# Channel attentions: both sides' parts are sent to DRAM together, and the stacks of tile t+2 are issued between the two transfers of tile t's maxima

## The edit

`store_and_stack` is cut in two. `store` issues the stores of both sides, one after the other, without waiting for the first to land or for its stack. `stack` waits for the stores and for a free set of stacks, and issues the twelve reads. For tiles 0 and 1 it follows the store at once. For tile t+2 it is issued between the transfer of tile t's maxima out to DRAM and their transfer in; the wait for the way out comes behind the twelve issues. No transfer is added or removed, and nothing changes on the other engines.

```diff
--- before.py
+++ after.py
@@ -492,13 +492,17 @@
 
 
 
-    def store_and_stack(self, e, t):
+    def store(self, e, t):
+        s = self.s
+        for side in range(2):
+            e.wait_ge(s.split, 8 * t + 4 * (side + 1))
+            e.dma_start(self.parts_dram[side, t].rearrange("a p d -> p a d"), self.parts[t % 2][side]
+                        ).then_inc(self.out_sems(t % 2)[side], DMA)
+
+    def stack(self, e, t):
         s, i = self.s, t % N_STACK
         for side in range(2):
-            out = self.out_sems(t % 2)[side]
-            e.wait_ge(s.split, 8 * t + 4 * (side + 1))
-            e.dma_start(self.parts_dram[side, t].rearrange("a p d -> p a d"), self.parts[t % 2][side]).then_inc(out, DMA)
-            e.wait_ge(out, DMA * (t // 2 + 1))
+            e.wait_ge(self.out_sems(t % 2)[side], DMA * (t // 2 + 1))
             if t < N_STACK:
                 e.wait_ge((s.q_set, s.k_set)[side], t + 1)
             else:
@@ -508,23 +512,31 @@
                             self.parts_dram[side, t, part].rearrange("(j i) d -> i j d", i=HD8)
                             ).then_inc(self.stack_sem(t), DMA)
 
-    def bounce_maxima(self, e, t):
-        s = self.s
-        e.wait_ge(s.side_read, self.use["maxima", t, 1] + 1)
+    def maxima_out(self, e, t):
+        e.wait_ge(self.s.side_read, self.use["maxima", t, 1] + 1)
         e.dma_start(self.max_dram[t].rearrange("a (r q) -> r a q", q=P), self.nmax_t[t % 2]
                     ).then_inc(self.max_out_sem(t), DMA)
+
+    def maxima_in(self, e, t):
         e.wait_ge(self.max_out_sem(t), DMA * (t // 2 + 1))
         e.dma_start(self.stacks[t % N_STACK][0][MAX_ROW:MAX_ROW + 3].rearrange("a j d -> a (j d)"), self.max_dram[t]
                     ).then_inc(self.max_in_sem(t), DMA)
 
     def sync(self, e):
+
+
         self.begin_sync(e)
         for g in STEPS:
             for kind, t, phase in self.table[g]:
                 if kind == "load" and phase == self.store_phase:
-                    self.store_and_stack(e, t)
+                    self.store(e, t)
+                    if t < 2:
+                        self.stack(e, t)
                 elif kind == "maxima" and phase == 1:
-                    self.bounce_maxima(e, t)
+                    self.maxima_out(e, t)
+                    if t + 2 < NT:
+                        self.stack(e, t + 2)
+                    self.maxima_in(e, t)
 
 
 class Stage0(ChannelAttention):
```

## The program it belongs to

```python
def _L0_xattn_ref(q, k, v, gamma):          # stage 0 of the kernel
    h = 8; dq = Dq // h                      # Dq = 64 rows, 8 per head
    qh = q.reshape(B, h, dq, Lq); kh = k.reshape(B, h, dq, Lk); vh = v.reshape(B, h, dv, Lk)
    qk = jnp.einsum('bhdq,bhdl->bhql', qh, kh) * scale
    sm = jax.nn.softmax(qk, axis=-1)
    ret = jnp.einsum('bhql,bhdl->bhdq', sm, vh)
    return gamma * ret.reshape(B, Dv, Lq)

def _L2_xattn_ref(mask, encodings, w_in, b_in, w_out, b_out, w_ct, b_ct, local_size):   # stage 4
    q, k, v = jnp.split(x @ w_in.T + b_in, 3, axis=-1)       # heads of 8 again
    scores = jnp.where(band, q @ k.T / sqrt(d), neg)         # |i - j| <= 64
    o = softmax(scores) @ v ...                              # then two projections
```

## Baseline

| | |
|---|---|
| median of 3 runs | 3014.43 us (3008.18 to 3014.64) |
| profiled execution, its own time | 3008.38 us |
| its span in the trace | 3006.6 us |
| mean granted TensorE clock | 0.944 |
| PE busy | 2638.4 us (88%) |
| DVE busy | 1980.4 us (66%) |
| ACT busy | 1515.6 us (50%) |
| POOL busy | 1028.2 us (34%) |
| queue q1 (the one SyncE issues on) | 146.95 MB, 22.9% of 16 engines' span |

### Profiler output for the unedited kernel

The page is one execution under the profiler, slowest core; times in us unless marked ns, Lnnn a source line. Parts: engine busy times, 40 slices in busy tenths (PEclk is TensorE's granted clock), DMA queues, the critical chain, the costliest instruction groups (busy, mean ns, idle before and its releaser), DMA issues.

```text
span 3006.6 us, 52391 instructions
## 1 busy us (share of the span) xinstructions
PE 2638.4 (88%) x19660; PEld 1604.9 (53%) x19774; DVE 1980.4 (66%) x4370; ACT 1515.6 (50%) x2989; POOL 1028.2 (34%) x1094
## 2 busy tenths in 40 slices
PE   4999897589999999869999999795899974689999
PEld 1555455345555555536666666563676752354556
DVE  7888414799999999765656565456455659754221
ACT  2555312289999999736666666311233335421110
POOL 6220000578888888713323232104111103200000
PEclk9999998899999999979999999796899996789999
DMA  5432000055556655430000000102322310020000
GB/s 124 75 73 52 33 1 20 5 98 115 113 115 117 117 116 110 85 137 1 1 1 1 1 1 1 41 1 47 59 53 55 61 55 4 1 82 1 7 7 15
DMA packets 376540, 150.30 MB, mean 50 GB/s; under 512 B 282688, under 2 KB 370880, under 8 KB 375296
## 3 DMA queue, kind: packets, MB, share of 16 engines
q1 hardware_dynamic: 376288, 146.95, 22.9%
HBM read 58.03 MB, written 15.47 MB: 24 GB/s over the span
## 4 chain that ended last, share of the span: by engine, by line
PE 54%; DVE 24%; DMA 7%; ACT 6%; POOL 3%; issue 3%; SPq 2%; another core or an unknown queue 1%; POOLq 0%; DVEq 0%; ACTq 0%
DVE l_mx L1511 12%; PE psum L990 11%; PE psum L1766 7%; PE psum L1011 7%; ACT l_probs_i L1575 5%; PE psum L301 4%; PE psum L1809 4%; PE psum L1758 4%; PE psum L282 2%; PE psum L1799 2%; PE psum L263 2%; SPq L507 2%; DMA l_max_dram<-l_nmaxt 2%; DVE l_nmax L345 2%; PE psum L1779 1%
## 5 line engine op out<-in xcount | busy, mean ns | idle before, releaser
L1511 DVE TENSOR_REDUCE l_mx<-psum 128x1 f32<-128x512 f32 x1024 | 630.7, 676 | 18.9 <-remote 17.9
L1575 ACT ACTIVATE l_probs_i<-psum,l_mx,l_sq 128x1024 uint8<-128x1024 f32 x512 | 611.5, 1200 | 22.4 <-PE psum L1407 21.4
L1665 POOL CAST l_probs_t<-l_probs_x 128x2048 bf16<-128x2048 uint8 x256 | 484.1, 1892 | 40.9 <-DMA l_probs_x<-l_probs_i 27.2
L415 ACT ACTIVATE l_probs<-psum 128x512 f32<-128x512 f32 (+1 forms) x512 | 250.9, 541 | 374.5 <-PE psum L285 216.6
L345 DVE TENSOR_REDUCE l_nmax<-psum 128x2 f32<-128x512 f32 (+1 forms) x512 | 294.0, 614 | 135.0 <-PE psum L266 107.6
L1420 PEld LDWEIGHTS psum<-l_v_nat,l_probs_t 128*128 128x128 bf16 x4096 | 241.2, 97 | 185.6 <-POOL l_probs_t L1665 10.6
L990 PE MATMUL psum<-l_yT,l_up 128*128 128x512 f32 (+2 forms) x640 | 288.3, 598 | 1.1 <-issue 1.1
L1910 ACT ACTIVATE l_swapped<-psum,l_cols 64x512 f32<-64x512 f32 x256 | 174.9, 683 | 207.5 <-PE psum L1766 204.3
L1420 PE MATMUL psum<-l_v_nat,l_probs_t 128*128 128x16 bf16 x4096 | 245.0, 170 | 7.3 <-POOL l_probs_t L1665 6.8
L1852 DVE SCALAR_TENSOR_TENSOR l_by_cos<-psum,l_cols,l_rope 128x512 f32<-128x512 f32 x128 | 96.1, 751 | 226.2 <-ACT l_swapped L1910 183.0
L263 PE MATMUL psum<-l_k_stack,l_q_stack 96*128 96x256 bf16 (+1 forms) x1024 | 192.8, 273 | 19.2 <-DMA l_k_stack<-l_parts_dram 12.8
(11 more groups left out here) (346 smaller groups left out, 4791.3 us busy)
## 6 DMA issues: line engine op xcount, KB each, us to landing
l_q_stack<-l_parts_dram SPq DMA_DIRECT2D x192, 64.0 KB
l_k_stack<-l_parts_dram SPq DMA_DIRECT2D x192, 64.0 KB
l_probs_x<-l_probs_i SPq DMA_TRANSPOSE x256, 2.8
l_parts_dram<-l_parts0q SPq DMA_DIRECT2D x16, 192.0 KB, 2.0
l_parts_dram<-l_parts0k SPq DMA_DIRECT2D x16, 192.0 KB, 4.4
l_parts_dram<-l_parts1q SPq DMA_DIRECT2D x16, 192.0 KB, 2.0
l_parts_dram<-l_parts1k SPq DMA_DIRECT2D x16, 192.0 KB, 4.6
x_res<-x SPq DMA_DIRECT2D x4, 512.0 KB, 5.8
```

What stands on the lines that cost most here:

```text
L1511: e.tensor_reduce(self.mx[:, n % 4, b:b + 1], self.kit.bank(u % MAX_RING), AX.X, ALU.max).then_inc(s.maximum, 1)
L1575: e.activation(self.probs_i[n % RING][:, half * HALF:(half + 1) * HALF], self.kit.bank(3 + 2 * (u % 2), 2), ACT.Exp, bias=self.mx[:, n % 4 ...
L1665: e.tensor_copy(self.probs_t[n % RING].rearrange("p (c two) n -> p c two n", two=2), pairs).then_inc(s.whole, 1)
```

## Expected

TensorE was taken to bound stage 0, so late maxima stall it: 62 us (stage 0) + 30 (stage 4) - 7 (earlier starts) = +85, taken as +70, giving 3085 us, range 3035 to 3115.

## Timing with the edit

Run time went up by 4.7%.

| | before | after |
|---|---|---|
| median of four runs | 3014.07 us | 3154.62 us (3151.55 to 3159.14) |
| profiled span | 3006.6 us | 3153.6 us |
| mean granted TensorE clock | 0.944 | 0.926 |

The ratio is 1.0472, with a 95% interval of 1.0454 to 1.0491: about 140 us slower. The direction was forecast, the size was not: 3085 us was predicted, and the range ended at 3115. In what follows "the way out" is the transfer of a tile's maxima to DRAM, and "the way in" the transfer that brings them back into `q_stack`.

A forecast was written before the change was run, and what follows sets the result against it.

The forecast's parts named there:

- Which wait ends last: Stage 0: TensorE, busy throughout, stalls for the maxima, landing near 80.7 instead of before 75.9 behind twelve stacks.
- The size of the stall: Stage 0: 4.8 us a tile, 62 us over 13 tiles; stage 4: 3.5 us a tile, taken as 30 us.
- The step that failed: Stalls in stages 0 and 4 counted as 62 + 30 us of waiting, with no term for slower matmuls behind them.
- The gain at the start: First turned scores come sooner: some 5 us in stage 0, stage 4's start about 2 us, together 7 us off.
- The discount: Sum of +85 us lowered to +70, since twelve stacks back to back may flow faster than six.
- The strongest way to the other side: Way in lands within 2 us of issue, no stall, both starts gain: about 2998 us; chance of faster 0.09.

## Review

### Why the prediction was too low

The main cause of the measured outcome: the change puts twelve stack transfers, 768 KB, ahead of the way in, the 24 KB with which a tile's maxima come back from DRAM. TensorE stalls for them once a tile (2.2 to 5.6 us in tiles 1 to 13 of stage 0), and in the tiles read it then works at half its clock, for 4.9 us in one of them. With that one transfer issued ahead of the twelve stacks instead of behind them, everything else as changed, the kernel took 2976.1 us against 3154.6 us, and 3013.4 us before. The other part of the change is not to blame: with both stores sent together and the stacks issued as early as before, the kernel took 2992.0 us. The Trainium skill says in "DMA: Bandwidth & Descriptors", section "Queues, rings and completion order", that each DMA engine consumes the descriptors of a queue in ring order; the traces agree as far as they go, since the work that needs the way in began 8 us after its issue with twelve stacks ahead of it. It is not the whole queue that stands still: the next tile's stores, issued behind the way in at 100.90 and 101.32 us, were already moving from 102 to 103 us, where the rate was 200 GB/s against 75 to 83 from 98 to 101 us, before them. No run here put the way in on another queue, so order in the queue and sharing of the engines are not told apart.

Point by point:

- **Which wait ends last.** The prediction said that TensorE, busy throughout in stage 0, would stall for the maxima because the way in queues behind the stacks' data. Right in what TensorE waits for and that the stacks ahead delay it; whether by order or by sharing stays open, as said above. The idle time of TensorE before the turned scores rose from 28.9 to 124.9 us.
- **The size of the stall.** It added 4.5 us for six more stacks, at 85 GB/s, to the 7.0 us that six took with a small transfer behind them, and got a stall of 4.8 us a tile in stage 0 and 3.5 us in stage 4. Measured: 4.6 us in the mean of stage 0's tiles 1 to 13, and 3.9 us in those of stage 4. Over these tiles of both stages it forecast 62 + 30 = 92 us of new idle time, and 59.6 + 36.7 = 96.3 us came. With six stacks ahead of the way in instead of twelve, the maxima were there 7.9 instead of 12.8 us after the way out, which is 4.9 us for 384 KB, or about 80 GB/s. The rate of 85 GB/s was well chosen.
- **The step that failed: the stall was priced as idle time alone, and the work behind it at its old length.** In the stalls that were read the granted clock went from 1.00 to 0.50 towards the end and stayed there for 4 to 5 us of full work. TensorE's busy time rose by 50.2 us with the same matmuls. With the stalls filled by 42 or 50 matmuls whose result nobody reads, the clock stayed at 1.00 in the steady tiles and the kernel took 3102.7 us, 52 us less, though the maxima came about as late (12.0 us after the way out in the tile read). The page before gave a hint: its PEclk row reads 9 in the four slices of stage 0, and 8 in the seventh and eighth slice, where TensorE is busy only 7 and 5 tenths. Durations gave another: four turned scores took 1.01 us at 59.35 us of stage 0 and 0.61 us at 75.92, so what slow work costs could be read there. They do not show what brings it on, since TensorE was slow before that wait as well (four of the first scores took 1.20 us at 41.70, against 0.60 us in the steady tiles), and the clock column reads 1.00 at both. The Trainium skill describes the pattern in "TensorE: Matmul & The Clock Gate", section "HAM oscillation — how this bites in real kernels": a kernel that waits for a DMA in every tile pays for the fall of the clock in every tile. The trace agrees, 0.50 behind the two stalls read by windows, against 1.00 in the tiles without one.
- **The gain at the start.** It counted 7 us, 5 of them in stage 0, for maxima that go out sooner. In stage 0 they did go out sooner (47.01 against 52.79 us), but the first turned scores began at 59.4 us of the span in both kernels, since the stacks of tile 2 now stood ahead of the way in. In stage 4 the wait before its first turned scores was 7.3 us, against 7.7 before. With the way in issued first, stage 0's began at 51.3 us. The gain is real, and the stacks ahead of the way in took it back.
- **The discount.** It cut the sum of 85 us to 70 because twelve stacks back to back might flow faster than six. No row said so, and they did not: the stalls were as long as the rate of six stacks gave. Without this discount the forecast would have been 3099 us, still 56 us short.
- **The strongest way to the other side** was a way in that lands within 2 us of its issue, with 2998 us. It did not happen in this order, and 2998 is 9 us below what the two gains, 7 us together, give. In the order in which no stacks stand ahead of the way in, the kernel took 2976.1 us.

The sum with its parts as measured: 96.0 us of idle time before the turned scores and 50.2 us of slower matmuls make 146.2 of 147.0 us.

### What to carry to other kernels

Between a small transfer that an engine will wait for and that wait, put no bulk transfers on the same queue: filling SyncE's waiting time with issues looks free in the timeline, but the data that they start lie ahead of whatever is issued next. Issue the small one first and the bulk behind it. When a change puts a stall into a stage where TensorE was busy throughout, price the stall and then the work behind it at the low clock; here the second was half as large as the first.

### What the runs showed of the hardware that was not expected

- A stall of about 5 us brought the clock down, and it stayed down over 4.91 us of uninterrupted matmuls; four turned scores took 1.01 us there and 0.60 us at the full clock. A wait of 0.51 us (half of the stacks ahead) was followed by turned scores of 0.60 us.
- The clock can also fall after the wait. The shortest stall of stage 0 of the changed kernel took 2.15 us, up to 224.94 us. The clock read 1.00 through it, and 0.50 only when TensorE had been busy again for about 1 us; the first four turned scores still took 0.61 us. The two windows behind it:

```profile
224.94:225.94 1.00, 1.00 (x9) 0.88 (x10) 0.13 (x1) 0.51 (x2) 0.03 (x1) 0.91 0.05 14
225.94:226.94 1.00, 1.00 (x11) 0.36 (x13) 1.00 (x5) 0.58 (x2) 0.92 (x2) 0.50 0.00 0
```

- Results that nobody reads can pay: 42 useless matmuls, 4.76 us, in a stall that was there anyway went with a tile 3.0 us shorter (21.43 against 24.47 us), of which 0.8 us is a shorter way of the maxima (12.0 against 12.8 us).
- The stacks' reads do not fill the DMA engines. In windows of 1 us from 2324 to 2331 us of the kernel after, where at most the small way in moved beside them, the share of busy time was 0.62 to 0.68 and the rate 72 to 88 GB/s. From 102 to 103 us, where stores ran beside them, the window reads 1.01 and 200 GB/s.
